# Order of two stages: the mixture stage first, the recurrent stage second, in a kernel on eight cores

## What was changed

The mixture stage now runs first and the recurrent stage second. Norm, transposes (into banks 4 to 7) and gate matmuls (20 columns, without delta) of the next step stand inside the mixture step, and the gating is computed for each step's four blocks. The stage writes g, not s, to scratch, and the multiply with g and the addition of x stand in the recurrent step. The fold runs in the last mixture step behind the first part of the second product; delta has matmuls of its own (one column). The first four blocks of x have a buffer each and are loaded before all but two of the WiT loads. In the first step the second product runs its first two parts in halves. Three weight tensors come in a layout that needs one piece for each partition (W_xp, wga), or straight into place (Bst1, Bst2, scaled by VectorE and no longer by GpSimd).

```diff
 @blk.sync
+    x_load(0); x_load(1); ...cc, idb...; x_load(2); x_load(3)      # four buffers, no wait
+    ...
+    g_store(i): wait sl_done; dma g_d[i] <- gt[i % 2]
+    end_load(i): dma gld[i % 2] <- g_d[i]; dma xl[i % 2] <- x_d[i]
 @blk.gpsimd
-    Wxp, WinTl, wga, WBC, W_in (32 pieces), W_out; WiT as the last recurrent step frees W_in; WoT
+    wit_load(0); wit_load(1); wga; Bst1; Bst2
+    e.wait_ge(x_in[3], 16)
+    for k in range(2, 32):
+        wit_load(k)
+    ...WoT in 4 pieces...
+    e.wait_ge(xn_done, NB)
+    ...Wxp...
+    for q in range(4):
+        e.wait_ge(base_mm, NG * (NS - 1) + q + 1)
+        ...WinTl, piece q...
+    for g in range(4, 8):
+        e.wait_ge(base_mm, NG * (NS - 1) + g + 1)
+        for k in range(4 * g, 4 * g + 4):
+            win_load(k)
+    ...WBC...
+    e.wait_ge(fold_mm, KC)
+    for k in range(16):
+        win_load(k)
+    e.wait_ge(dn_mm, 4 * NS)
+    ...W_out...
 @blk.tensor
+    def delta(s):
+        e.wait_ge(bcr_done, s + 1)
+        for b in range(4):
+            for kc in range(KC):
+                c = kc * T + b * 128
+                i = e.matmul(bank(MISC)[:, b:b + 1], xnT[s % 2][:, c:c + 128], wdl[:, kc:kc + 1],
+                             start=(kc == 0), stop=(kc == KC - 1))
+        i.then_inc(dl_mm, 1)
     # mixture step, second product
+    parts = [(p, 0, NF) for p in range(4)]
+    if s == 0:
+        parts = [(0, 0, 16), (1, 0, 16), (0, 16, NF), (1, 16, NF), (2, 0, NF), (3, 0, NF)]
+    for p, f0, f1 in parts:
+        for fc in range(f0, f1):
+            if s + 1 < NS:
+                if p == 1 and fc == 24:
+                    transpose(4 * (s + 1) + 2, 6)
+                    transpose(4 * (s + 1) + 3, 7)
+            elif p == 2 and fc == 8:
+                wpro(0)
+            elif p == 2 and fc == 16:
+                delta(0)
+            elif p == 3 and fc == 8:
+                decay(0)
             ...two matmuls of 512 columns...
+        if s + 1 < NS:
+            if p == 0:
+                transpose(4 * (s + 1), 4)
+                transpose(4 * (s + 1) + 1, 5)
+            elif p == 1:
+                gate(s + 1, 0)
+            elif p == 2:
+                prelude(s + 1, 0)
+        elif p == 0:
+            fold()
     # recurrent step
-            if mc in TR_AT: transpose(...)
-            if mc in GATE_AT: gate(...)
             if mc == WPRO_AT: wpro(s + 1)                           # 14 before, 11 now
+            if mc == DELTA_AT: delta(s + 1)                         # 13
 @blk.scalar
-    e.activation(ss[p % 2][:], bank(BB[p % 2], 512, 2), AF.Copy)    # s out of PSUM
-    e.activation(bank(2 * p, 512, 2), bank(2 * p, 512, 2), AF.Silu)
+    e.activation(gt[i % 2][:], bank(2 * (i % 4), 512, 2), AF.Silu)  # g out of PSUM, to scratch
+    # in each mixture step: table loads around inv_std, fm and gate_exp
 @blk.vector
     # mixture group g of step s
     e.tensor_tensor(q4(hv), q4(u1), w1b, op=ALU.mult)
+    if s + 1 < NS and g in STAT_AT:                                 # g = 0, 1, 3, 5
+        stats(4 * (s + 1) + STAT_AT[g])
     e.scalar_tensor_tensor(q4(vv), q4(P[g % 2]), 0.0, w2b, op0=ALU.max, op1=ALU.mult)
     e.tensor_tensor(hv, hv, vv[:], op=ALU.add)
+    if s + 1 < NS and g in NORM_AT:                                 # g = 0, 1
+        norm(4 * (s + 1) + NORM_AT[g])
     # after the groups
+    norm(4 * (s + 1) + 2); norm(4 * (s + 1) + 3); gating(s + 1, 0)  # about 25 small operations
     # recurrent step, as each out block ends
+    e.tensor_tensor(gld[i % 2][:], bank(BB[i % 2], 512, 2), gld[i % 2][:], op=ALU.mult)
+    e.tensor_tensor(xl[i % 2][:], xl[i % 2][:], gld[i % 2][:], op=ALU.add)
```

More of the change, by code:

```diff
@@ L96, in build_program @@
     bgr = at("bgr", NE, F32)
[L97 to L101, removed]
+    wga = at("wga_s", KC * GC, BF16)
+    gl = at("gl", 4 * GC, F32)
+    llm = at("llm", 4 * 32, BF16)
+    w1c = at("w1c", 4, BF16)
+    w2c = at("w2c", 4, BF16)
+    wdl = at("wdl", KC, BF16)
     hcar = at("hcar", MC, F32)
@@ L108, in build_program @@
     dsm = [at(f"dsm{i}", 4, F32) for i in range(5)]
+    gsm = [at(f"gsm{i}", 4 * NE, F32) for i in range(5)]
+    gcol = [at(f"gcol{i}", 4, F32) for i in range(2)]
     xnT = [at(f"xnT{i}", KC * T, BF16) for i in range(2)]
     a_WA = top[0]
-    W_in = at("W_in", 32 * 1024, BF16)
-    WiT = at("WiT", 32 * 1024, BF16, a_WA)
+    WiT = at("WiT", 32 * 1024, BF16)
+    WinTl = at("WinTl", 16 * 1024, BF16, a_WA)
+    W_in = at("W_in", 32 * 1024, BF16, a_WA)
     a_WB = top[0]
[L114 to L120, removed]
-    p0 = top[0]
+    WoT = at("WoT", 32 * 1024, BF16)
+    W_out = at("W_out", 16 * 1024, BF16, a_WB)
+    ych = [at(f"ych{i}", MC * T, BF16, a_WB + 32768 + 16384 * i) for i in range(2)]
+    p0 = top[0]
+    hw = at("hw", NF * T, BF16)
+    p_u1 = top[0]
+    u1 = at("u1", 4 * T, BF16)
+    p_vv = top[0]
+    vv = at("vv", 4 * T, BF16)
+    p_gt = top[0]
+    gt = [at(f"gt{i}", DM, F32) for i in range(2)]
+    lr = at("lr", T, BF16)
+    w1r = at("w1r", T, BF16)
+    w2r = at("w2r", T, BF16)
+    Bst1 = at("Bst1", NG * 128, BF16)
+    Bst2 = at("Bst2", NG * 128, BF16)
+    p_x = top[0]
+    xld = [at(f"xld{i}", DM, F32) for i in range(2)]
+    xnb = [at(f"xnb{i}", DM, BF16) for i in range(2)]
+    p_end = top[0]
+    top[0] = p0
     xi = [at(f"xi{i}", T, BF16) for i in range(3)]
@@ L224, in _, with x_load @@
             def _(e):
[L225 to L230, removed]
+                def x_load(b):
+                    s, k = divmod(b, 4)
+                    if s == 0:
+                        e.dma_start(out=x0[k][:], in_=x_d[b * 128:(b + 1) * 128, :]).then_inc(x_in[k], 16)
+                    else:
+                        e.wait_ge(xn_done, b - 3 if s == 1 and k < 2 else b - 1)
+                        e.dma_start(out=xld[k % 2][:], in_=x_d[b * 128:(b + 1) * 128, :]).then_inc(x_in[k % 2], 16)
                 def xnT_store(s):
@@ L273, in _ @@
[L273 to L287, removed]
+                    g_store(4 * s)
@@ new lines, in _ @@
+                    if s + 1 < NS:
+                        xnT_store(s + 1)
+                    if s + 2 < NS:
+                        x_load(4 * (s + 2))
+                        x_load(4 * (s + 2) + 1)
+                    for p in range(1, 4):
+                        g_store(4 * s + p)
+                e.wait_ge(g_out[0], 16 * NB // 2)
+                e.wait_ge(g_out[1], 16 * NB // 2)
+                e.wait_ge(dn_mm, 4 * NS)
+                e.wait_ge(hw_done, NG * NS)
+                end_load(0)
@@ new lines, in _ @@
+                end_load(1)
+                for i in range(NB):
+                    s, p = divmod(i, 4)
+                    e.wait_ge(o_done, i + 1)
+                    e.dma_start(out=out_d[i * 128:(i + 1) * 128, :], in_=xl[i % 2][:]).then_inc(o_out[i % 2], 16)
+                    if p == 0 and s + 2 < NS:
+                        e.wait_ge(xz_mm, 32 * (s + 1))
+                        e.dma_start(out=xnT[s % 2][:], in_=xnT_d[s + 2]).then_inc(xn2_in[s % 2], 16)
+                    if i + 2 < NB:
+                        end_load(i + 2)
@@ L356, in wpro, with gate @@
-                def wpro(s):
-                    e.wait_ge(gt_done, 4 * (s + 1))
+                def gate(s, bk):
+                    e.wait_ge(fm_done, 4 * (s + 1))
+                    if s:
+                        e.wait_ge(sl_done, 4 * (s - 1) + 1)
+                    else:
+                        e.wait_ge(wga_in, 16)
+                    x = xnT[s % 2]
+                    for b in range(4):
+                        for kc in range(KC):
+                            c = kc * T + b * 128
+                            i = e.matmul(bank(bk)[:, b * GC:(b + 1) * GC], x[:, c:c + 128],
+                                         wga[:, kc * GC:(kc + 1) * GC], start=(kc == 0), stop=(kc == KC - 1))
+                    i.then_inc(gate_mm, 1)
@@ new lines, in prelude @@
+                def prelude(s, b0):
+                    e.wait_ge(gate_done, s + 1)
+                    if s:
+                        e.wait_ge(sl_done, 4 * (s - 1) + 2)
+                    for b in range(4):
+                        c = slice(b * 128, (b + 1) * 128)
+                        for j in range(4):
+                            e.matmul(bank(b0)[32 * j:32 * j + 32, c], llm[:, b * 32:(b + 1) * 32],
+                                     idb[:], start=True, stop=True, tile_position=(0, 32 * j))
+                        e.matmul(bank(b0 + 1)[:, c], w1c[:, b:b + 1].broadcast_to([128, 128]), idb[:],
+                                 start=True, stop=True)
+                        i = e.matmul(bank(b0 + 2)[:, c], w2c[:, b:b + 1].broadcast_to([128, 128]), idb[:],
+                                     start=True, stop=True)
+                    i.then_inc(pre_mm, 1)
@@ new lines, in low_rank, with fold @@
+                def low_rank(g, w, first):
+                    for j in range(4):
+                        r = slice(32 * j, 32 * j + 32)
```

(154 more changed lines are left out.)

659 lines of the change are left out of this document (252 added, 407 removed).

## What the kernel has to compute

```python
xn = layernorm(x)                                  # x: 8 x 4096 x 1024, one sequence a core
# recurrent branch
xi, z = split(xn @ W_in)                           # 1024 -> 2 x 2048
proj  = xi @ W_xp                                  # 129 columns: delta, B_raw (64), C_raw (64)
a = exp(softplus(proj[:, :1]) * -exp(A_log))       # one decay for each row
h = scan(h_t = a_t * h_(t-1) + (B_raw @ W_B) * xi) # along the 4096 rows
s = (((C_raw @ W_C) * h + D * xi) * silu(z)) @ W_out
# mixture branch: 4 experts, the best 2, low rank 4
scores = softmax(xn @ Wg.T + bg); w = the two best scores
hid_e = relu(xn @ Wi.T + (xn @ A_e.T) @ B_e.T)     # 1024 -> 4096
g = silu(sum over e of w_e * (hid_e @ Wo.T))       # 4096 -> 1024
return x + s * g
```

## The kernel as it stood

| | value |
|---|---|
| time, three runs | median 2053.42 us, 1838.75 to 2103.97 us |
| the profiled execution | 1856.65 us; its span on the slowest core 1855.1 us |
| spans of the eight cores | 1830.7 to 1855.1 us |
| mean granted TensorE clock | 0.973 on the slowest core, 0.974 on core 4, 0.988 to 0.991 on the others |
| busy | PE 1764.1 us (95%), DVE 943.0 us (51%), ACT 430.3 us (23%), POOL 52.3 us |
| moved by DMA | 151.97 MB, 82 GB/s over the span |

### One profiled run, no edit

How to read it: one execution, slowest core, us unless ns; L and a number is a source line. 1 busy time by engine, 2 the same in 40 slices (tenths; PEclk the granted TensorE clock), 3 DMA queues, 4 the chain that set the end, 5 groups by cost and what they waited for, 6 DMA issues and landing times.

```text
span 1855.1 us, 24888 instructions; the slowest of 8 cores (1830.7 to 1855.1 us)
## 1 busy us (share of the span) xinstructions
PE 1764.1 (95%) x8896; PEld 766.8 (41%) x8896; DVE 943.0 (51%) x1126; ACT 430.3 (23%) x625; POOL 52.3 (3%) x85
## 2 busy tenths in 40 slices
PE   2697999999999999999999999999999999999998
PEld 1343334443434344434444444444444444444443
DVE  2491773939395766768252533615426244162451
ACT  1231332323233333322221211202112112121120
POOL 5000000000000000012100000000000000000000
PEclk9797888999999999999999999999999999999999
DMA  9993302222121312068943012030120210301102
GB/s 180 206 198 67 103 25 90 69 80 77 54 87 57 103 46 69 36 136 137 190 77 125 35 58 101 1 125 35 57 103 1 94 66 15 145 1 69 68 1 91
DMA packets 51336, 151.97 MB, mean 82 GB/s; under 512 B 8336, under 2 KB 8464, under 8 KB 49168
## 3 DMA queue, kind: packets, MB, share of 16 engines
q1 hardware_dynamic: 30240, 115.47, 17.9%
q0 software_dynamic: 20976, 34.92, 12.6%
HBM read 143.33 MB, written 41.94 MB: 100 GB/s over the span
## 4 chain that ended last, share of the span: by engine, by line
PE 87%; DVE 4%; issue 4%; DMA 4%; ACT 1%; another core or an unknown queue 0%; DVEq 0%; SPq 0%; ACTq 0%
PE ps L496 24%; PE ps L517 24%; PE ps L417 19%; PE ps L452 13%; DMA xld<-x 3%; PE ps L467 2%; PE ps L428 2%; DVE tb L808 1%; PE ps L359 1%; DVE hb L799 1%; DMA bgr<-bg 1%; PE ps L367 0%; ACT sz L607 0%; DVE bst L649 0%
## 5 line engine op out<-in xcount | busy, mean ns | idle before, releaser
L417 PE MATMUL ps<-xnT,W_in 128*128 128x512 bf16 x2048 | 493.9, 390 | 0.0
L496 PE MATMUL ps<-xnT,WiT 128*128 128x512 bf16 x2048 | 462.8, 380 | 0.0
L496 PEld LDWEIGHTS ps<-xnT,WiT 128*128 128x128 bf16 x2048 | 191.4, 98 | 240.5 <-issue 25.4
L417 PEld LDWEIGHTS ps<-xnT,W_in 128*128 128x128 bf16 x2048 | 190.4, 100 | 239.7 <-issue 74.0
L452 PE MATMUL ps<-W_out,ych 128*128 128x512 bf16 x1024 | 235.7, 393 | 9.4 <-DMA W_out<-w_out 9.4
L517 PE MATMUL ps<-WoTb,hw 128*128 128x512 bf16 x1024 | 226.3, 379 | 0.0
L849 DVE TENSOR_TENSOR st<-ps,st 128x1024 f32<-128x1024 f32 x32 | 39.2, 1225 | 342.5 <-ACT ps L635 342.5
L632 ACT ACTIVATE u<-ps 128x2048 bf16<-128x2048 f32 x64 | 120.1, 1877 | 380.8 <-PE ps L467 380.8
L836 DVE TENSOR_TENSOR hw<-u,w1r 128x2048 bf16<-128x2048 bf16 x64 | 78.4, 1225 | 201.8 <-ACT u L632 201.8
L840 DVE SCALAR_TENSOR_TENSOR vv<-ps,w2r 128x2048 bf16<-128x2048 f32 x64 | 146.7, 2292 | 40.4 <-PE ps L467 40.4
L452 PEld LDWEIGHTS ps<-W_out,ych 128*128 128x128 bf16 x1024 | 102.8, 101 | 137.7 <-issue 45.5
(11 more groups left out here) (87 smaller groups left out, 874.0 us busy)
## 6 DMA issues: line engine op xcount, KB each, us to landing
xld<-x SPq DMA_DIRECT2D x60, 512.0 KB, 4.1
xnT<-xnT SPq DMA_DIRECT2D x16, 1024.0 KB, 7.0
s_scr<-ss SPq DMA_DIRECT2D x32, 512.0 KB, 2.6
st<-s_scr SPq DMA_DIRECT2D x32, 512.0 KB, 3.4
xt<-x SPq DMA_DIRECT2D x32, 512.0 KB, 4.4
out<-xt SPq DMA_DIRECT2D x32, 512.0 KB, 2.6
W_in<-w_in POOLq DMA_DIRECT2D x32, 256.0 KB, 73.4
WiT<-wi_t POOLq DMA_DIRECT2D x32, 256.0 KB, 4.9
```

The source lines that it names most:

```text
L417: i = e.matmul(bank(XZ[q % 3]), W_in[:, c:c + 128], x[:, kc * T:(kc + 1) * T], start=(kc == 0), stop=(kc == KC - 1))
L496: i = e.matmul(P[g % 2][:, j * 512:(j + 1) * 512], WiT[:, c:c + 128], x[:, kc * T:(kc + 1) * T], start=(kc == 0), stop=(kc == KC - 1))
```

## Forecast, written ahead of the run

TensorE was taken to bound the kernel nearly everywhere, busy 95% of 1855 us. 1855 - 44 + 12 - 9 + 12 + 11 - 16 + 5 - 13 = 1813 us on this core; 1808 us with the others quicker, range 1778 to 1845.

## On the chip

Faster: a run takes 3.1% less time than it did.

The changed kernel takes 1782.8 us (median of four runs, 1782.0 to 1784.0). The ratio to the kernel before, run beside it, is 0.9694 with a 95% interval of 0.9682 to 0.9706: 3.1% faster. The kernel before took 1837.9 and 1838.8 us beside it, 1838.5 to 1843.8 us in later runs and once 1854.7 us. The profiled execution of before is a long one among them (1856.65 us): its cores 4 and 5 had a clock of 0.974 and 0.973, while core 0 (0.989) had a span of 1832.4 us. Core 0 of before and core 6 of after (1782.4 us, the slowest) are compared from here on. Core 0 is one of the quicker cores of before, so the comparison covers 50.0 of the 55.5 us between the executions (1838.3 and 1782.8 us).

What follows compares the result with a forecast made beforehand.

Steps and rivals of the forecast that it cites:

- TensorE's waits in the recurrent steps: Recurrent steps: VectorE drops norm and statistics, so TensorE's waits (12.9 us on tb, 5.5 on llg in 540) shrink: -16 us.
- The start: Head: x lands before most weights and no fold stands ahead; first mixture matmul at about 30 us, not 74.5: -44 us.
- Fold and first decay at the stage change: Stage change: the fold returns there with 128 matmuls, together with the first decay: +12 us.
- The wait for W_out: W_in and W_out load under the last mixture step, so the 9.4 us wait goes: -9 us.
- Weights in the first mixture step: First mixture step: both mixture weights land at about 128 us, later than the second product wants them: +12 us.
- Delta matmuls: The delta column loses its free ride in the gate matmuls; 256 more matmuls of that form: +11 us.
- Statistics between the multiplies of a mixture group: Mixture steps: statistics squeezed between a group's two multiplies leave TensorE about 1 us of slack there: +5 us.
- the way to 1880 us: Mixture steps: gating chain outlasts the third product part, VectorE's additions hold back matmuls, about 8 us in each of eight steps.
- Clock: The stretch at clock 0.85 cost 27 us in 180; half of that expected again: -13 us.

## Looking back

### Why the prediction was right in direction and short in size

Measured: 1782.8 us against 1838 to 1844 us before, 3.1% faster. The forecast was 1808 us (range 1778 to 1845), faster by over 2% as the likeliest case. Its sum began at 1855 us, so that it forecast 47 us; from the 1838 us of the usual execution it leaves only 30, where 55 were measured. Most mechanisms named were the ones that acted; the size of one failed, that of TensorE's waits in the recurrent steps. That the result still lies in the range is in part luck: the two largest errors, some 16 us each, have opposite signs.

The main cause, outright: TensorE no longer waits for VectorE in the recurrent steps (some 32 us), and the fold with its weights no longer stands ahead of the first large matmul (44 us, of which 28 are given back in the first mixture step and 11 at the stage change, while a wait of 12 us for W_out is saved). These figures compare core 0 of before (1832.4 us) with the slowest core of the changed kernel (1782.4 us). By stages: the head ahead of the first large matmul fell from 70.7 to 26.7 us, the recurrent stage from 804.2 to 741.9 us and the end by 0.9 us, while the mixture stage grew from 950.6 to 1007.8 us. Much of what the mixture stage gained in length is work that moved there (18 us of transposes and gates, 11 us of fold and first decay); what is really lost there is 28 us in its first step. Point by point:

- **The start, forecast -44 us: right**, -44.0 us on the cores compared (70.7 to 26.7 us). The forecast was worked out for core 5, where it was 47.8 us, so that the agreement to a tenth is luck. It hangs on the fold leaving the head: with the weight loads of the kernel before held until x had landed, that kernel became 0.7% slower, because TensorE then stood 31.3 us for the fold's weights. That run also left the DMA more than half idle in the first 20 us, so it does not tell what x first by itself is worth; at most some 8 us, by an estimate from its rows.
- **Fold and first decay at the stage change, +12 us: right**, 11.2 us. The wait for W_out went, as forecast at -9 us, 11.9 us on core 0.
- **Weights in the first mixture step, +12 us: mis-sized.** It lasts 149.8 us where the others last 121.6. The last quarter of WoT came at 131.4 us, close to the 128 us worked out; but the waits (15.8 us) also brought the granted clock down to 0.83 between 100 and 150 us, some 5 us which no term allowed for, and 7 us were lost ahead of the second product. With three quarters of the WoT loads left out, the kernel took 1762.5 us and the clock was 1.00 there. The Trainium skill has such waits on the page "TensorE: Matmul & The Clock Gate", section "HAM oscillation — how this bites in real kernels": a matmul engine that has waited for DMA is throttled again and begins its next work on the slower clock. The trace agrees: behind the second wait 16 matmuls took 6.55 us, where 16 take 3.63 us later on.
- **TensorE's waits in the recurrent steps, -16 us over eight steps: the step of the argument that failed.** The forecast took the idle time that two rows named (18.4 us in 540) as the whole of it and expected part of it to stay. The runs show some 32 us, all of it gone. The period of a step fell from 99.8 to 93.15 us: 1.8 us are matmuls that moved to the other stage, less the delta matmuls that were added, and 4.85 us are waits. Over six periods, one of them without statistics, the waits are 27 us; the last step, in which VectorE also made the gating before, gives 5 more. (Of the 4.85 us, the profile names 3.9 as waits on VectorE.)
- **Why all of it went.** VectorE needs 3.64 us for each group for which TensorE needs 3.88, so it has about 4 us of slack in the 16 groups of a step. In the kernel before two things used that up together: some 9 us of norm and statistics, and 3 to 5 us in which VectorE stood at the head of the step for a second copy of x. Either alone is nearly hidden: statistics put back into the changed kernel cost 1.0 us a step (1791 us), and the one step of before that had the stand but no statistics took 95.2 us, next to no wait. Together they show: with 3.0 us more at the head of the step the changed kernel lost 3.9 us a step (1808 us). Taken out of the kernel before, the norm and statistics were worth 4.8 us in a step that had both (some 23 us in all), with the PSUM bank that transposes and gates share handed over as before; the second copy of x was worth 1.8 us a step or a little more, 10.6 us over six periods and 5 at W_out. From core to core of one execution of before, the time of the six periods grows by 1 us for each us of that stand (19.1 us and 594.8 us on core 6, 25.0 us and 600.7 us on core 3). One us of the period of before is not covered by what was put back (97.0 + 1.8 = 98.8 against 99.8); the statistics put back take 7.2 us of VectorE from start to next start, where some 9 us stood before, which may be that microsecond. It was not tried apart.
- **Delta matmuls, +11 us: too much.** Thirty-two take 0.8 us from start to next start, 6.4 us in all. The price had been taken from a group's busy time, which counts the pipelined tail of each short burst. For the same reason transposes and gates, 3.8 us a step by the busy time of their rows, are 2.6; they moved at no cost, as said.
- **Statistics between the multiplies of a mixture group, +5 us: did not happen.** From the second step on TensorE has no idle time on VectorE there, and the 25 small gating operations were hidden too, so the way to 1880 us was not taken.
- **Clock, -13 us: wrong by its starting point.** The sum began at 1855.1 us, the slowest core of an execution in which two cores ran at 0.973. The usual executions were 13 to 19 us shorter than that one, and the seven steps behind the first ran at 1.00 after the change. From core 0, at 1832.4 us, the same sum without the clock term gives 1803 us.

From there to 1782 us, 21 us down: the recurrent waits give 16 more than forecast, the delta matmuls 5, the statistics 5, W_out 3 and the fold 1, and the first mixture step takes 16 more. Some 7 us stay. Of these, 1.7 us are gating matmuls that left the last recurrent step and are counted in the first mixture step, and 0.9 us are at the end. The rest, 4.5 us, lies in the first recurrent step of before, over and above its wait for W_out; core 0 had a clock of 0.94 to 0.95 there, between 80 and 200 us, but no run took it apart.

### What to carry to other kernels

When a stage is to come first, list what its first matmul needs; work that only the other stage needs (here a fold with 4.7 MB of weights) is dear in the head, where its weights are waited for; at the stage change its weights arrive unnoticed and it costs only its own matmuls (7.8 us for the fold). Where the second engine of a pipelined pair has only a few per cent of slack in a step, add up its work and its own waits before pricing a relief: either alone may seem cheap, and once the slack is gone each further microsecond shows one for one. Where such a wait differs in length from step to step or from core to core, one trace already tells what it is worth. Start a sum from the core and the execution that stand for the usual case, and price small matmuls from start to next start.

### What the runs showed of the hardware

The first matmuls of the kernel run at about half speed although the profile gives the granted clock as 1.00 there. Timeline of TensorE in the changed kernel, at the start and in a later step:

```profile
21.83 1.86 PE L348 MATMUL ps<-idb,xnb 128*128 128x128 bf16 x16 [2.16 <-DVE xnb L741]
...
26.67 3.62 PE L460 MATMUL ps<-xnT,WiT 128*128 128x512 bf16 x8 [0.23 <-issue]
...
385.27 1.06 PE L348 MATMUL ps<-idb,xnb 128*128 128x128 bf16 x16
```

Sixteen transposes take 1.86 us against 1.06 later, and eight matmuls of 512 columns 3.62 us, where 16 take 3.63 us later on. So in these profiles the clock column does not show the slow start. That the first matmuls are slow agrees with what the Trainium skill says on the page "TensorE: Matmul & The Clock Gate", section "What's actually happening", that the throttled clock is the default and activity releases it.

VectorE at work without a gap needs 3.64 us for the five operations of a group, and TensorE 3.88 us for its 18 matmuls: two engines 6% apart, of which the profile of the recurrent steps before shows one at 95% or more and the other at two thirds, because VectorE idles while the out projection runs.
